# Query features, normalised rows and neighbour sums in PSUM, an earlier first norm, and half-precision token lists

## The edit

The relu of the query features is written back over its source in PSUM banks 4 and 5, the scaled features go to banks 0 and 1, the normalised rows to banks 0 and 1, and the neighbour sums stay in banks 4 and 5 through both passes of their norm; SBUF tiles qr and tn are gone. The first norm is cut in three: statistics and moments come before the gate, the inverse roots and both passes right behind the low halves of the features. The gate product has both halves of its weight in one matmul of 16 columns, and the token lists carry the token number as the bits of one float16 value, where two products (own row and tile row) were added before. The wait counts of the semaphores follow. The core of the diff:

```diff
 # query features (ScalarE, then VectorE)
-                    if past(i):
-                        act.wait_ge(sem["x2_sb"], 2 * i)
-                    act.activation(qr[:, cc, :], two(4 + c), ACT.Relu, scale=sv[:, S_Q:S_Q + 1]).then_inc(sem["q_relu"], 1)
+                    act.activation(two(4 + c), two(4 + c), ACT.Relu, scale=sv[:, S_Q:S_Q + 1]).then_inc(sem["q_relu"], 1)
-                    tt(qe[:, cc, :], qe[:, cc, :], qr[:, cc, :], ALU.add).then_inc(sem["q_phi"], 1)
+                    tt(qe[:, cc, :], qe[:, cc, :], two(4 + c), ALU.add).then_inc(sem["q_phi"], 1)
-                        stt(qe[:, 2 * c + k, :], qe[:, 2 * c + k, :], ksum[:, 2 * c + k:2 * c + k + 1], two(c)[:, k, :], ALU.mult, ALU.mult).then_inc(sem["q_hat"], 1)
+                        stt(two(c)[:, k, :], qe[:, 2 * c + k, :], ksum[:, 2 * c + k:2 * c + k + 1], two(c)[:, k, :], ALU.mult, ALU.mult).then_inc(sem["q_hat"], 1)
-                    act.activation(qh[:, 0, 2 * c:2 * c + 2, :], qe[:, 2 * c:2 * c + 2, :], ACT.Copy).then_inc(sem["q_hi"], 1)
+                    act.activation(qh[:, 0, 2 * c:2 * c + 2, :], two(c), ACT.Copy).then_inc(sem["q_hi"], 1)
-                    tt(qh[:, 1, cc, :], qe[:, cc, :], qh[:, 0, cc, :], ALU.subtract).then_inc(sem["q_lo"], 1)
+                    tt(qh[:, 1, cc, :], two(c), qh[:, 0, cc, :], ALU.subtract).then_inc(sem["q_lo"], 1)
 # normalised rows
-                    act.activation(tn[:, j, :], x2[:, j, :], ACT.Identity, scale=rs[:, j, :], bias=nm[:, j, :]).then_inc(sem["tn_sb"], 1)
+                    act.activation(bank[j][0:T, :], x2[:, j, :], ACT.Identity, scale=rs[:, j, :], bias=nm[:, j, :]).then_inc(sem["tn_sb"], 1)
-                    act.activation(tab2[:, j, 0:D], tn[:, j, :], ACT.Copy).then_inc(sem["tn_hi"], 1)
+                    act.activation(tab2[:, j, 0:D], bank[j][0:T, :], ACT.Copy).then_inc(sem["tn_hi"], 1)
-                    tt(tab2[:, j, D:2 * D], tn[:, j, :], tab2[:, j, 0:D], ALU.subtract).then_inc(sem["tn_lo"], 1)
+                    tt(tab2[:, j, D:2 * D], bank[j][0:T, :], tab2[:, j, 0:D], ALU.subtract).then_inc(sem["tn_lo"], 1)
 # neighbour sums, and the first norm (normal() is cut in row_stats, moments, inverse_roots)
-                    stt(hh[:, j, :], bank[4 + j][0:T, :], sv[0:T, S_H:S_H + 1], bias_bc[0:T, :], ALU.mult, ALU.add).then_inc(sem["h_sb"], 1)
+                    stt(bank[4 + j][0:T, :], bank[4 + j][0:T, :], sv[0:T, S_H:S_H + 1], bias_bc[0:T, :], ALU.mult, ALU.add).then_inc(sem["h_sb"], 1)
+                if past(i):
+                    dve.wait_ge(sem["tn_sb"], 2 * i)
+                h_stats(0)
                 h_rows(1)
+                h_stats(1)
+                moments(i, sem["h_step"], 1.0, 0)
                 if prev is not None:
                     gate(prev)
 ...
+                inverse_roots(i, sem["h_step"], 0)
+                for j in range(G):
+                    stt(bank[4 + j][0:T, :], bank[4 + j][0:T, :], mv[:, j, 0:1], gamma_bc[0:T, :], ALU.subtract, ALU.mult).then_inc(sem["h_gam"], 1)
+
+                dve.wait_ge(sem["h_step"], NORM_STEPS * (i + 1))
+                dve.wait_ge(sem["h_gam"], 3 * i + 3)
+                for j in range(G):
+                    stt(hh[:, j, :], bank[4 + j][0:T, :], rs[:, j, :], xg[:, j, :], ALU.mult, ALU.add).then_inc(sem["h_res"], 1)
                 if nxt is not None:
                     halved(nxt, 1)
                     means(nxt, 0)
-                if past(i):
-                    dve.wait_ge(sem["tn_sb"], 2 * i)
-                normal(i, hh, sem["h_sb"], sem["h_step"], 1.0, 0)
-                for j in range(G):
-                    stt(hh[:, j, :], hh[:, j, :], mv[:, j, 0:1], gamma_bc[0:T, :], ALU.subtract, ALU.mult).then_inc(sem["h_gam"], 1)
-
-                dve.wait_ge(sem["h_step"], NORM_STEPS * (i + 1))
-                dve.wait_ge(sem["h_gam"], 3 * i + 3)
-                for j in range(G):
-                    stt(hh[:, j, :], hh[:, j, :], rs[:, j, :], xg[:, j, :], ALU.mult, ALU.add).then_inc(sem["h_res"], 1)
 # TensorE, start of group(): when the query product may overwrite banks 4 and 5
-                    pe.wait_ge(sem["h_sb"], 2 * i)
+                    pe.wait_ge(sem["h_res"], 2 * i)
 # gate on TensorE; VectorE adds logits[:, :, 1, :] in one more operation
-                        last = three(bank[2][0:T, 8 * j:8 + 8 * j], tT[:, 0, k, both(j)], tT[:, 1, k, both(j)],
-                                     Wg[:, 0, k, :], Wg[:, 1, k, :], k == 0, k == KC - 1)
+                        wmm(logits[:, j], tT[:, 0, k, both(j)], Wg[:, :, k, :], start=(k == 0), stop=False)
+                        last = wmm(logits[:, j, 0, :], tT[:, 1, k, both(j)], Wg[:, 0, k, :], start=False, stop=(k == KC - 1))
 # token lists: TensorE
-                    for v in range(2):
-                        last = wmm(bank[7][:, 0:COLS], slot_p[:, k, v, :], slot_c[:, k, :], start=False, stop=False, skip_group_check=True)
+                    last = wmm(bank[7][:, 0:COLS], slot_p[:, k, :], slot_c[:, k, :], start=False, stop=False, skip_group_check=True)
 # token lists: VectorE
-                ts(tile_row[:], tile_row[:], G * 128.0, None, ALU.add).then_inc(done, 1)
+                ts(id_bits[:], id_bits[:], G * 128.0, None, ALU.add).then_inc(done, 1)
+                dve.wait_ge(done, base + 21)
+                dve.tensor_copy(id_value[:], id_bits[:].bitcast(F16)).then_inc(done, 1)
-                    ts(slot_p[:, k, 0, :], iota_c[:, 0:128], posr[:, j, k:k + 1], own[0:T, :], ALU.is_equal, ALU.mult).then_inc(sem["slot_oh"], 1)
-                    ts(slot_p[:, k, 1, :], iota_c[:, 0:128], posr[:, j, k:k + 1], tile_row[0:T, j:j + 1], ALU.is_equal, ALU.mult).then_inc(sem["slot_oh"], 1)
+                    ts(slot_p[:, k, :], iota_c[:, 0:128], posr[:, j, k:k + 1], id_value[0:T, j:j + 1], ALU.is_equal, ALU.mult).then_inc(sem["slot_oh"], 1)
-            dve.tensor_copy(idx_all, bank[7][:, 0:COLS]).then_inc(sem["idx_set"], 1)
+            listed_ids = gelc.rearrange("p c n -> p (c n)")[:, 0:COLS // 2].bitcast(F16)
+            dve.tensor_copy(listed_ids, bank[7][:, 0:COLS]).then_inc(sem["idx_set"], 1)
+            dve.wait_ge(sem["idx_set"], 1)
+            ts(idx_all, listed_ids.bitcast(I16), -float(ID_BASE), 0.0, ALU.add, ALU.max).then_inc(sem["idx_set"], 1)
```

More of the change, by code:

```diff
@@ L12 @@
 I32 = mybir.dt.int32
+I16 = mybir.dt.int16
 U32 = mybir.dt.uint32
@@ L49 @@
 HELD = 4
+ID_BASE = 1024
 OVER = NS + NE - HELD
@@ L157, in gps_layer_kernel @@
         tok = sb("tok", [128, 2], I32)
-        own = sb("own", [128, 1], F32)
-        tile_row = sb("tile_row", [128, 2], F32)
+        id_bits = sb("id_bits", [128, 2], I16)
+        id_value = sb("id_value", [128, 2], F32)
         counted = sb("counted", [T, 1], F32)
@@ L192, in gps_layer_kernel @@
         iota_c = over[0:T, spare:spare + COLS]
-        slot_p = over[0:T, spare + COLS:spare + COLS + 4 * 128].rearrange("p (k v n) -> p k v n", k=2, v=2)
+        slot_p = over[0:T, spare + COLS:spare + COLS + 2 * 128].rearrange("p (k n) -> p k n", k=2)
         behind = (OVER - 1) * FFB + 2 * TAIL
         slot_c = over[0:T, behind:behind + 2 * COLS].rearrange("p (k n) -> p k n", k=2)
-        assert spare + COLS + 4 * 128 <= (OVER - 1) * FFB and behind + 2 * COLS <= OVER * FFB - SLOTS // 2 * T
+        assert spare + COLS + 2 * 128 <= (OVER - 1) * FFB and behind + 2 * COLS <= OVER * FFB - SLOTS // 2 * T
         idx_all = ohs[:, 1200:1200 + 2 * COLS].bitcast(I32)
@@ L294, in gps_layer_kernel @@
         den_rows = bank[2][0:TERMS, 128:128 + GT]
+        logits = bank[2][0:T, 0:4 * NE].rearrange("p (j v e) -> p j v e", j=G, v=2)
         half_ff = FFB // 2
@@ L488, in _ @@
             sp.wait_ge(sem["sched2_set"], 1)
-            sp.wait_ge(sem["idx_set"], 1)
+            sp.wait_ge(sem["idx_set"], 2)
             for e in range(NE):
@@ L832, in _ @@
             act.wait_ge(sem["yd_zero"], 16)
-            act.wait_ge(sem["disp_set"], 10)
+            act.wait_ge(sem["disp_set"], 8)
             onehots(0, 0)
@@ L864, in gate @@
             def gate(i):
-                act.wait_ge(sem["gate_dve"], GATE_STEPS * i + 6)
+                act.wait_ge(sem["gate_dve"], GATE_STEPS * i + 7)
                 if past(i):
-                    act.wait_ge(sem["gate_dve"], GATE_STEPS * (i - 1) + 11)
+                    act.wait_ge(sem["gate_dve"], GATE_STEPS * (i - 1) + 12)
                 for j in range(G):
@@ L1123, in slot_list @@
             def slot_list(i, j):
[L1124 removed]
+                pe.wait_ge(sem["slot_oh"], 8 * i + 4 * j + 4)
                 for k in range(2):
[L1126 to L1127 removed]
+                    last = wmm(bank[7][:, 0:COLS], slot_p[:, k, :], slot_c[:, k, :], start=False, stop=False, skip_group_check=True)
                 last.then_inc(sem["slot_ps"], 1)
@@ L1213, in of_self @@
                 def of_self(j):
-                    pe.wait_ge(sem["q_relu"], 2 * i + j + 1)
-                    pe.wait_ge(sem["q_neg"], 2 * i + j + 1)
```

(54 more changed lines are left out.)

5 lines of the change are left out of this document (1 added, 4 removed).

## The computation

```python
xn = layernorm(x)
mean = segment_sum(xn[src], dst) / deg
h = layernorm(xn @ W_self.T + mean @ W_neigh.T + bias) * gamma + beta
q, k, v = split(xn @ w_qkv.T)                    # 8 heads of 64
q, k = elu(q * 0.125) + 1, elu(k) + 1
att = (q @ (k.T @ v)) / (q @ k.sum + 1e-8)       # per head
x2 = x + h + att @ w_out.T + b_out
t = layernorm(x2)
p = softmax(t @ gate_w.T + gate_b)               # 8 experts, the top 2 are kept
out = x2 + shared_experts(t) + sum(top2(p) * gelu_expert(t))
```

## Baseline

| | |
|---|---|
| time, median of 3 runs | 2285.58 us (2281.53 to 2285.96) |
| time of the profiled execution | 2284.43 us |
| its span | 2282.6 us |
| granted TensorE clock, mean | 0.972 of full speed |
| busy: TensorE, its weight load | 2074.4 us (91%), 1391.5 us (61%) |
| busy: VectorE, ScalarE, GpSimd | 1567.9 us (69%), 1089.6 us (48%), 1323.6 us (58%) |
| stretch from 560 to 1500 us, in the loop over groups: TensorE, VectorE, ScalarE, GpSimd busy | 910.25, 737.42, 526.10, 727.26 of 940 us |
| TensorE's waits for gathered rows in that stretch | 28.2 us, 19 times |

### Its profile

The page is one execution under the profiler, slowest core; times in us unless marked ns, Lnnn a source line. Parts: engine busy times, 40 slices in busy tenths (PEclk is TensorE's granted clock), DMA queues, the critical chain, the costliest instruction groups (busy, mean ns, idle before and its releaser), DMA issues. The chain is left out here.

```text
span 2282.6 us, 46905 instructions
## 1 busy us (share of the span) xinstructions
PE 2074.4 (91%) x13232; PEld 1391.5 (61%) x13233; DVE 1567.9 (69%) x3840; ACT 1089.6 (48%) x2118; POOL 1323.6 (58%) x1370
## 2 busy tenths in 40 slices
PE   4997987899999999999999999993899999789998
PEld 2544554566666666666666666662666666557776
DVE  6887995567788777777787778775344444346666
ACT  3555674554655465546554655431344344323332
POOL 3665665777777777777777777740222222244443
PEclk9999999999999999999999999995999999989999
DMA  8647554788788788888888888873445455557675
GB/s 281 215 117 246 197 171 131 206 264 260 248 250 260 247 251 254 261 248 249 249 260 248 249 252 258 248 237 115 132 162 164 150 163 166 156 186 263 241 265 194
DMA packets 190000, 497.24 MB, mean 218 GB/s; under 512 B 42012, under 2 KB 54812, under 8 KB 188152
## 3 DMA queue, kind: packets, MB, share of 16 engines
q0 software_dynamic: 92720, 309.47, 45.6%
q1 hardware_dynamic: 66505, 135.52, 17.1%
q10 hardware_dynamic: 30719, 51.60, 6.0%
HBM read 373.91 MB, written 122.50 MB: 217 GB/s over the span
## 5 line engine op out<-in xcount | busy, mean ns | idle before, releaser
L664 POOL DMA_INDIRECT region<-table,idx x122 | 116.5, 955 | 359.3 <-PE bank L1315 268.9
L624 POOL DMA_INDIRECT Wff<-table,ebuf x225 | 235.7, 1047 | 69.0 <-issue 67.5
L624 POOL DMA_INDIRECT region<-table,ebuf x225 | 224.4, 998 | 84.0 <-issue 80.4
L333 PE MATMUL bank<-Wff,region 128*125 128x512 f16 (+1 forms) x636 | 245.1, 385 | 11.8 <-DVE region L2044 6.4
L631 POOL DMA_INDIRECT Wff<-table,ebuf x200 | 218.6, 1093 | 61.0 <-issue 61.0
L334 PE MATMUL bank<-Wff,region 128*125 128x512 f16 (+1 forms) x636 | 243.9, 384 | 0.0
L335 PE MATMUL bank<-Wff,region 128*125 128x512 f16 (+1 forms) x636 | 243.6, 383 | 0.0
L1151 PE MATMUL bank<-region,ohs 128*125 128x512 f16 x850 | 198.5, 389 | 45.0 <-DMA region<-table,ebuf 45.0
L631 POOL DMA_INDIRECT region<-table,ebuf x200 | 202.9, 1015 | 60.9 <-issue 60.9
L1151 PE MATMUL bank<-Wff 128*125 128x512 f16 x850 | 188.3, 380 | 0.0
L1151 PEld LDWEIGHTS bank<-region,ohs 128*125 128x125 f16 x850 | 114.5, 139 | 118.3 <-DMA region<-table,ebuf 55.6
(11 more groups left out here) (328 smaller groups left out, 5562.2 us busy)
## 6 DMA issues: line engine op xcount, KB each, us to landing
yd<-region ACTq DMA_DIRECT2D x59, 512.0 KB, 3.1
x2d<-region SPq DMA_DIRECT2D x25, 512.0 KB, 6.5
table<-region SPq DMA_DIRECT2D x25, 512.0 KB, 4.2
region<-x2d SPq DMA_DIRECT2D x25, 512.0 KB, 5.0
table<-region POOLq DMA_DIRECT2D x50, 250.0 KB, 3.4
xnt<-region POOLq DMA_DIRECT2D x25, 500.0 KB, 4.0
region<-xnt SPq DMA_DIRECT2D x25, 500.0 KB, 5.0
x2t<-region SPq DMA_DIRECT2D x25, 500.0 KB, 4.4
```

Of the source, the lines that this page charges most:

```text
L333: wmm(ps, xh, wh, start=first, stop=False)
L624: pool.indirect_dma_start(out=ring[j][:, s, :], out_offset=None, in_=table, in_offset=bass.IndirectOffsetOnAxis(ap=ebuf[j][:, 2 * s:2 * s ...
L664: pool.indirect_dma_start(out=tg[:, c, :], out_offset=None, in_=table2, in_offset=bass.IndirectOffsetOnAxis(ap=idx[:, 2 * turn + c:2 * tur ...
```

## Measured

New time over old: 0.9859, so faster.

The changed kernel takes 2250.82 us (median of 4 runs, 2250.51 to 2252.49) against 2285.3 us; the ratio estimated from all runs is 0.9859, with a 95% interval from 0.9847 to 0.9871 (the two medians alone give 0.9849). So it is faster, clear of noise, but by 1.4 to 1.5%, less than 2%. The profiled execution took 2250.51 us, with a span of 2248.9 us.

What follows compares the result with a forecast made beforehand. GpSimd's gathers were taken to bound the loop, with TensorE in slack: 2285.6 us less 45 us (five operations) and 2 us (end of the lists) gave 2239 us; predicted 2241 us, between 2226 and 2265.

Steps and rivals of the forecast that it cites:

- GpSimd's gathers set the pace of the loop: Loop over 25 groups: GpSimd starts 34 gathers in 46.23 us; VectorE operations reading two large SBUF operands coincide with long ones.
- five operations that get a PSUM operand: Loop, VectorE: query addition, low halves of query features and normalised rows, two neighbour passes; 1.8 us per group, 45 us.
- the low half of the scaled features: Loop, VectorE: subtraction of the query features' low halves lies over a 1.42 us gather; 0.47 us per group saved.
- TensorE needs 42.9 us per group, below GpSimd's 44.4 us: Loop: TensorE's need falls from 44.1 to 42.9 us per group, below GpSimd's new 44.4, so TensorE keeps slack.
- of the attention product for VectorE, behind a gate delayed by 1 us: Loop: moved norm delays gate about 1 us, against about 3 us slack; 3.5 us waits per group would give 2290 us.
- the strongest way to slower: Loop: PSUM banks held longer, or attention product waiting for VectorE; 2290 us with 3.5 us waits per group; slower 0.09.
- The saved list and gate matmuls only lengthen TensorE's wait: Loop, TensorE: four of eight list matmuls (0.7 us) and eight of 24 gate matmuls (0.5 us) go, only lengthening its wait.
- The end of the lists gives 2 us: Outside the loop: the end of the token lists may give 2 us.

## Review

### Why the prediction was right, and where it was 10 us off

The forecast was 2241 us, from 2226 to 2265; the time is 2250.8 us.

- **GpSimd's gathers set the pace of the loop, and VectorE's operations with two large SBUF operands lengthen them: right, and the main cause of the gain.** The forecast for that term was 45 us, by five operations that get a PSUM operand. The 850 gathers last 834.3 us in place of 881.6 us, their idle time grew by 3.7 us, and the last one ends 43.6 us earlier. With the query features and the normalised rows alone in PSUM, same operations in the same order, the gathers were 24.0 us shorter and the time fell from 2286.5 to 2264.4 us. Cutting the largest SBUF + SBUF operation, the addition of beta to the rows of x, which the change leaves alone, into four, on the kernel before, shortened them by 22.2 us and the time from 2285.6 to 2263.7 us. A gather that starts under such an operation ends 0.82 to 0.84 us after that operation, and the changed operations, with one operand in PSUM, cover as many starts and cost nothing. The Trainium skill ("SBUF — State Buffer", Who interferes with whom) says that a VectorE instruction with two SBUF inputs contends with a GpSimd instruction that reads SBUF, and that one with at most one does not, outside its 2-port modes. The trace agrees with that rule: the five operations cost the gathers 31.5 us in 930 us with two SBUF operands, and nothing with one in PSUM. The Trainium skill's account, in the same section, that a tensor_tensor did not stall a DMA issued from GpSimd is not borne out for these gathers, which take their row numbers from SBUF: the 1.21 us addition lengthened them by 0.98 us.

- **Five operations give 1.8 us per group, 45 us in all: too high, and the sum came out near it in part by luck.** The 31.5 us in 930 us are 1.5 us per group, an estimated 39 us in 25 groups. The term that was too large is the low half of the scaled features: 0.47 us in the group that the forecast was read from, 5.0 us in 20 groups in fact. The rest of the 47.3 us comes from operations that the change did not touch. The addition of beta costs the next gather 0.98 us when it begins 1.15 us behind a gather's start, as all 21 did before, but 0.31 us when it begins 0.47 us behind; in the changed kernel they spread between the two, and its cost fell from 20.6 to 13.0 us. The forecast did not have this.

- **TensorE needs 42.9 us per group, below GpSimd's 44.4 us: this is the step that failed.** The sum for its work was right (without waits 44.15 us per group before and 43.04 us after, in the mean of 19 groups), but it took no new wait. After, TensorE waits 1.3 to 1.6 us for the mean of the second tile in each group, 30.6 us in 21 times, where it had waited 1.5 us in all, so that a group takes 44.54 us; in the group shown below it needs 44.45 us (from 1003.74 to 1048.19 us), near 42.9 + 1.4 us, where GpSimd needs 43.8 us (34 of the 698 gathers that it made in 900 us). TensorE falls back behind the gathers, and the stretch from the last gather to the loads behind the loop grew from 9.4 to 20.2 us: 10.8 us of the 43.6 us were given back, about the whole miss. The wait that the forecast did look at, of the attention product for VectorE, behind a gate delayed by 1 us, is not among TensorE's waits. The chain in the changed kernel reads (VectorE's list operations and degree, ScalarE's mean, TensorE's transposes):

```profile
1002.23 0.31 DVE L1866 TENSOR_SCALAR Wff<-Wff,posr,id_value 125x128 f16<-125x128 f16 x1
1002.45 0.21 DVE L1727 SCALAR_TENSOR_TENSOR dg<-bank,counted,ones 125x1 f32<-125x1 f32 x1
1002.70 0.16 DVE L1729 RECIPROCAL dg<-dg 125x1 f32<-125x1 f32 x1
```

```profile
1003.00 0.69 ACT L830 ACTIVATE region<-bank,dg 125x512 f32<-125x512 f32 x1 [2.31 <-issue]
```

```profile
1003.74 0.65 PE L1208 MATMUL bank<-ident,region 125*128 125x125 f32 x4 [1.33 <-ACT region L830]
...
1048.19 0.65 PE L1208 MATMUL bank<-ident,region 125*128 125x125 f32 x4 [1.44 <-ACT region L830]
```

- **What made that wait.** The norm was moved ahead of the next tile's degree. So ScalarE gets the degree later and makes the one-hots of the group after later. Then it writes the normalised rows, the halves of the mean and the relu later, and VectorE, which reads them, reaches the second degree only at 1002.45 us. With the next tile's degree alone moved back between the inverse roots and the passes, TensorE waits for the mean no more, and the gap behind the last gather is 7.4 us. That version took 2248.3 us, only 2.5 us less, because its gathers were 12.8 us longer. With the one-hot sums moved forward too, TensorE waited 36.1 us for the banks instead and the kernel took 2257.7 us. So the strongest way to slower that the forecast named, banks held longer, was a real one, with 1.6 us per group, though in the changed kernel itself it did not show. But the order is not the whole cause. With the query features and normalised rows alone in PSUM, and the order of before, TensorE already waited 10.7 us for the mean, 21 times; with the norm moved alone, 16.0 us. Both together, with the neighbour sums in PSUM and fewer list and gate matmuls, make 30.6 us.

- **The saved list and gate matmuls only lengthen TensorE's wait: wrong in effect.** Lists and gate alone made the kernel before 17.5 us faster. Its gathers were 16.0 us shorter, at unchanged operands: VectorE's operations fall at other moments of the gathers (the addition of beta began 0.47 to 1.16 us behind a gather's start, and no longer always 1.15 us). Whether it is the matmuls or the four list operations that VectorE lost in the same edit that moved them was not separated. TensorE's waits grew by 4 us only, where 1.1 us per group were forecast. In the changed kernel, where TensorE is in front, taking lists and gate back costs 19.0 us, with its work 1.1 us longer per group. The parts overlap: alone they give 17.5, 22.2 (features and normalised rows) and 10.7 us (the norm, in SBUF), and the change with all of them 34.5 us.

- **The end of the lists gives 2 us: right.** From the loads to the first gather of expert tokens it takes 61.9 us in place of 65.0 us; with lists and gate alone it took 61.5 us, and with all but them 64.9 us. The stage behind them, which the change does not touch, takes 2.2 us longer; why, the traces do not show.

Sum, by the two traces: -43.6 (gathers) + 10.8 (TensorE behind them) - 3.1 (end of the lists) + 2.2 (behind) = -33.7 us, the difference of the spans.

What stays open is how far the moments can be forecast. Of four edits that left the operands where they were, two made the gathers shorter, by 16.0 us (lists and gate) and 9.1 us (norm), one made them longer, by 12.8 us (degree), and one left their sum as it was (gate product twice). Whether the lists' 16.0 us are theirs or luck was not settled; four memsets ahead of the addition of beta, meant to move it by 0.25 us, moved it by 0.03 us, and the time stayed at 2282.8 against 2282.6 us.

### What to carry to other kernels

Where GpSimd issues gathers without a pause, look which VectorE operations lie over the starts of the long ones: give one operand a place in PSUM, or cut a long operation in pieces, which was worth 22 us for one line here. Where TensorE was in front, the same edit cost 8.7 us. Before a faster engine is booked as gain, compare the next engine's need together with its waits, and look which short operation (here three of 0.2 us) the reordering puts behind a long one. When two edits each gain by shorter gathers, do not add their gains; run them together: the degree moved and beta in four gained 2.5 and lost 8.7 us on the changed kernel singly, and gained 18.9 us together (2231.9 us).

### What the hardware did that was not expected

- With the gate product run twice, 48 matmuls of 8 columns in a row (2.75 us) were followed in one group by a granted clock of 0.62 of full speed over 2 us, that is in part at the lower of its two levels (1.2 and 2.4 GHz), and 34 matmuls took 9.22 in place of 7.53 us. In 13 of 25 groups these 34 were slow (8.95 to 10.48 us), in 12 they took 7.53 us; what decides between the two is open. With 24 such matmuls they took 7.53 us in all 25 groups, and in the one looked at the granted clock was 1.00.
- The gather is held only if the operation lies over its start. One that begins 0.47 us behind its start leaves it at 0.95 us and itself takes its 1.21 us. In four traces with about 80 beta additions none began in the first 0.46 us of a gather (all stand 0.47 to 0.63 or 0.94 to 1.16 us behind its start), which may mean that VectorE is held as well; it was not tested.
- Operations with one SBUF operand were nearly harmless but not always: in the fastest version (degree moved, beta in four) the float32 to bfloat16 copy of den, over 20 starts, cost 2.2 us in 900 us, with the gather again ending 0.83 us after the copy, and in the changed kernel the 400-column list operation, over 10 starts, 0.9 us.
